# Two second biases folded into later operands, and the attention node passes reordered

## The edit

`h1` is stored without the second bias of layer 0. That bias is put into `bq`, `bk`, `bv` of layer 1 (through three small matmuls in the first join) and into `bo` of layer 1. For layer 1 its second bias is added to the rows of `x1` in the second edge pass, which reads `x1` and writes `x1b`; the last node pass reads `x1b`, and DVE adds it. POOL in the node passes only gathers. The lists of ACT and DVE in the node passes are new.

```diff
+        x1b = dram("x1b", NODES, D)
...
+        be2c, be2m = sb("be2c", [128, 1]), sb("be2m", [128, 128])
...
@@ join, vector @@
                     if k == 0:
+                        dve.tensor_scalar(be2m[:, :], ones[:, :], be2c[:, 0:1], None, ALU.mult).then_inc(s_wide, 1)
+                        dve.wait_ge(s_fold, 3)
+                        dve.tensor_tensor(bq[:, 1:2], bq[:, 1:2], banks[:, 4, 0:1], ALU.add).then_inc(s_folded, 1)
+                        dve.tensor_tensor(bk[:, 1:2], bk[:, 1:2], banks[:, 5, 0:1], ALU.add).then_inc(s_folded, 1)
+                        dve.tensor_tensor(bv[:, 1, :], bv[:, 1, :], banks[:, 6, 0:128], ALU.add).then_inc(s_folded, 1)
+                        dve.tensor_tensor(bo[:, 1, :], bo[:, 1, :], be2[:, 0, :], ALU.add).then_inc(s_folded, 1)
@@ join, tensor @@
+                    if k == 0:
+                        pe.matmul(banks[:, 4, 0:1], wq[:, 1, :], be2c[:, :], start=True, stop=True).then_inc(s_fold, 1)
+                        pe.matmul(banks[:, 5, 0:1], wk[:, 1, :], be2c[:, :], start=True, stop=True).then_inc(s_fold, 1)
+                        pe.wait_ge(s_wide, 1)
+                        pe.matmul(banks[:, 6, 0:128], be2m[:, :], wv[:, 1, :], start=True, stop=True).then_inc(s_fold, 1)
@@ edges, sync @@
+                    def load_x(g):
+                        if from_group(g, 2):
+                            sp.wait_ge(s_xst[g.u], g.h * 16)
+                        sp.dma_start(xr[g.u][0:g.P, :, :], rows_of(x1, g, D).rearrange("p (c f) -> p c f", c=T))\
+                          .then_inc(s_xl[g.u], 16)
+
+                    def store_x(g):
+                        sp.wait_ge(s_xa, g.n + 1)
+                        sp.dma_start(rows_of(x1b, g, D), xr[g.u][0:g.P, :, :].rearrange("p c f -> p (c f)"))\
+                          .then_inc(s_xst[g.u], 16)
+
+                    def step(g):
+                        if l == 1:
+                            if near(g, 0):
+                                load_x(g)
+                            if near(g, -1):
+                                store_x(near(g, -1))
+                        if near(g, 0):
+                            store(g)
@@ edges, vector @@
                             output(near(g, -1))
+                            if l == 1:
+                                shift(near(g, -1))
+                    def shift(g):
+                        P = g.P
+                        dve.wait_ge(s_xl[g.u], (g.h + 1) * 16)
+                        dve.tensor_tensor(xr[g.u][0:P, :, :], xr[g.u][0:P, :, :],
+                                          be2[0:P, 1, :].unsqueeze(1).to_broadcast([P, T, D]), ALU.add).then_inc(s_xa, 1)
@@ nodes, gpsimd @@
-                    def gain(g):
...
-                            pool.tensor_tensor(xb[0:P, :, :], xs[g.u][0:P, :, :],
-                                               be2[0:P, l, :].unsqueeze(1).to_broadcast([P, T, D]), ALU.add)\
-                                .then_inc(s_xb, 1)
...
-                        pool.tensor_tensor(to[0:P, :, :], sg[0:P, :, :], add, ALU.add).then_inc(s_o, 1)
@@ nodes, scalar @@
                     if last_layer:
-                        order = [(-2, norm1), (-6, norm3), (-2, scale), (-4, norm2), (-7, store), (-2, relu),
-                                 (-5, root3), (-1, root1), (-3, root2)]
+                        order = [(-2, norm1), (-7, store), (-4, norm2), (-2, scale), (-1, root1), (-6, norm3),
+                                 (-2, relu), (-5, root3), (-3, root2)]
                     else:
-                        order = [(-6, store), (-2, norm1), (-4, norm2), (-2, scale), (-1, root1), (-2, relu),
+                        order = [(-2, norm1), (-1, root1), (-5, store), (-2, scale), (-4, norm2), (-2, relu),
                                  (-3, root2)]
@@ nodes, vector @@
+                    def residual3(g):
+                        P = g.P
+                        dve.wait_ge(s_sg, g.n + 1)
+                        dve.wait_ge(s_xs[g.u], (g.h + 1) * 16)
+                        if from_group(g, 2):
+                            dve.wait_ge(N3.s_out, g.n - 1)
+                        dve.tensor_tensor(res[g.u][0:P, :, :], sg[0:P, :, :], xs[g.u][0:P, :, :], ALU.add).then_inc(s_o, 1)
...
-                    order = [(-2, rstd1), (-4, rstd2), (-3, residual), (-1, residual1),
-                             (-1, stats1), (-1, meanvar1), (-4, gain), (-3, stats2), (-3, meanvar2), (2, places)]
                     if last_layer:
-                        order = [(-2, rstd1), (-6, rstd3), (-4, rstd2), (-3, residual), (-5, stats3),
-                                 (-1, residual1), (-4, gain), (-3, stats2), (-1, stats1), (-5, meanvar3), (-1, meanvar1),
-                                 (-3, meanvar2), (2, places)]
+                        order = [(-2, rstd1), (-1, stats1), (-4, rstd2), (-5, residual3), (-6, rstd3), (-3, residual),
+                                 (2, places), (-1, meanvar1), (-5, stats3), (-4, gain), (-5, meanvar3), (-3, stats2),
+                                 (0, residual1), (-3, meanvar2)]
+                    else:
+                        order = [(-1, meanvar1), (-4, rstd2), (-3, residual), (0, residual1), (0, stats1),
+                                 (-3, stats2), (2, places), (-3, meanvar2), (-1, rstd1), (-4, gain)]
```

More of the change, by code:

```diff
@@ L326, in program @@
                       for l in range(LAYERS) for k in range(2)]
+            loads += [(be2c[:, :], a["ln2_b"][0, :].rearrange("(d a) -> d a", a=1))]
             loads += [(t[:, l, :], a[n][l, :].partition_broadcast(128)) for t, n in
@@ L857, in join @@
                 s_gat, s_scat = f_moved[k]
+                s_wide, s_fold, s_folded = sem("wide"), sem("fold"), sem("folded")
                 block = c2.enter_context(nc.Block())
@@ L1267, in edges @@
                 s_att, s_atT, s_wo, s_out = sem("att"), sem("atT"), sem("wo"), sem("out")
+                s_xl, s_xa, s_xst = pair("x_loaded"), sem("x_added"), pair("x_stored")
+                xr = [own(f"xr{u}", [128, T, D]) for u in range(2)] if l == 1 else None
                 s_gat = a_gathered[l]
@@ L1285, in store @@
                         sp.dma_start(sorted_rows(proj_rows, g), po[g.u][:, :, :]).then_inc(s_so[g.u], 16)
+                    def load_x(g):
[15 more added lines that the diff above has]
+                            store(g)
                     sp.dma_start(proj_rows[ZROW:ZROW + 128, :], bo[:, l, :]).then_inc(s_rest, 16)
-                    over_groups(sp, store)
+                    over_groups(sp, step, 1)
+                    if l == 1:
+                        for u in range(2):
+                            sp.wait_ge(s_xst[u], turns(u, 2) * 16)
                     for u in range(2):
@@ L1512, in nodes @@
                 r0, r1, y2T = (own(n, [128, 512]) for n in ("r0", "r1", "y2T"))
-                xo, sg, xb = (own(n, [128, T, D]) for n in ("xo", "sg", "xb"))
+                xo, sg = (own(n, [128, T, D]) for n in ("xo", "sg"))
                 res = [own(f"res{u}", [128, T, D]) for u in range(2)]
@@ L1522, in nodes @@
                 s_xt, s_h1T, s_w1, s_r0, s_r1 = sem("xt"), sem("h1T"), sem("w1"), sem("r0"), sem("r1")
-                s_w2, s_y2T, s_back, s_sg, s_o, s_xb = (sem(n) for n in ("w2", "y2T", "back", "sg", "o", "xb"))
+                s_w2, s_y2T, s_back, s_sg, s_o = (sem(n) for n in ("w2", "y2T", "back", "sg", "o"))
                 block = c2.enter_context(nc.Block())
                 PX, PR0, PR1, PF, PB = range(5)
-                out_ready = N3.s_out if last_layer else s_o
+                out_ready = N3.s_out if last_layer else s_sg
                 LAG = 7
@@ L1538, in _, with load_x, load_h @@
                 def _(sp):
+                    def load_x(g):
+                        if from_group(g, 2):
+                            sp.wait_ge(s_o, g.n - 1)
+                        sp.dma_start(xs[g.u][0:g.P, :, :], rows_of(x1b, g, D).rearrange("p (c f) -> p c f", c=T))\
+                          .then_inc(s_xs[g.u], 16)
+                    def load_h(g):
+                        if from_group(g, 2):
+                            sp.wait_ge(s_y, g.n - 1)
+                        sp.dma_start(hr[g.u][0:g.P, :, :], rows_of(table, g, D).rearrange("p (c f) -> p c f", c=T))\
+                          .then_inc(s_hr[g.u], 16)
                     def step(g):
+                        if last_layer and near(g, -5):
+                            load_x(near(g, -5))
                         if near(g, 0):
[L1541 to L1550, removed]
+                            load_h(g)
                     over_groups(sp, step, LAG)
@@ L1592, in step @@
                             gather(near(g, 1))
-                        if near(g, -4):
-                            gain(near(g, -4))
-                    over_groups(pool, step, LAG)
+                    over_groups(pool, step)
                 @block.tensor
@@ L1715, in gain @@
                         dve.wait_ge(N2.s_out, g.n + 1)
```

(19 more changed lines are left out.)

## The program it belongs to

```python
def _gt_layer(h, src, dst, Wq, bq, Wk, bk, Wv, bv, Wo, bo, W1, b1, W2, b2, g1, be1, g2, be2):
    Q = (h @ Wq + bq).reshape(n, H, DK)
    K = (h @ Wk + bk).reshape(n, H, DK)
    V = (h @ Wv + bv).reshape(n, H, DK)
    score = jnp.einsum('ehd,ehd->eh', K[src], Q[dst]) / np.sqrt(DK)
    score = jnp.exp(jnp.clip(score, -5.0, 5.0))
    wV = jax.ops.segment_sum(V[src] * score[:, :, None], dst, num_segments=n)
    z = jax.ops.segment_sum(score, dst, num_segments=n)
    attn = wV / (z[:, :, None] + 1e-06)
    h_att = attn.reshape(n, D) @ Wo + bo
    h = _layer_norm(h + h_att, g1, be1)
    ffn = jax.nn.relu(h @ W1 + b1) @ W2 + b2
    h = _layer_norm(h + ffn, g2, be2)
    return h
...
for l in range(L):
    h = _gt_layer(h, src, dst, Wq[l], ...)
...
x = _layernorm(x + _L1_gnn_ref(x, ...), axis=-1)
```

## Where the time went without the edit

| | us |
|---|---|
| median of 3 runs | 5569.4 (5557.16 to 5572.53) |
| profiled execution: its time, its span | 5555.88, 5554.2 |
| PE busy | 3973.5 (72%) |
| DVE busy | 3604.6 (65%) |
| ACT busy | 2585.2 (47%) |
| POOL busy | 3478.8 (63%) |
| DMA, mean | 113 GB/s, 626.53 MB |

### Profiler output for the unedited kernel

One profiled execution on the slowest core, in us unless ns is written; L12 is line 12 of the kernel. 1 busy time (PEld: TensorE's weight loads), 2 busy tenths in 40 slices (PEclk: granted clock), 3 DMA queues, 4 the chain that ended last, 5 costly groups with the idle time before them and its releaser, 6 DMA issues. The chain is left out here.

```text
span 5554.2 us, 86881 instructions
## 1 busy us (share of the span) xinstructions
PE 3973.5 (72%) x18851; PEld 2665.8 (48%) x18851; DVE 3604.6 (65%) x12419; ACT 2585.2 (47%) x6277; POOL 3478.8 (63%) x3574
## 2 busy tenths in 40 slices
PE   4588878866666777777677777677777766666665
PEld 2366757734344666666433333466666642222222
DVE  7888864468884555555488888455555547666666
ACT  2355534458882212222277777222222217777777
POOL 0077750067776777777566666677777756666665
PEclk9899985589998888888799999788988878888887
DMA  4344446656663333333333333233333333333333
GB/s 110 115 150 149 153 126 167 165 119 151 148 141 91 102 101 102 104 101 102 81 104 105 105 105 104 84 101 103 102 103 104 102 86 99 106 107 106 108 106 94
DMA packets 635825, 626.53 MB, mean 113 GB/s; under 512 B 116723, under 2 KB 472540, under 8 KB 635744
## 3 DMA queue, kind: packets, MB, share of 16 engines
q1 hardware_dynamic: 492426, 341.32, 21.6%
q0 software_dynamic: 101120, 207.49, 15.6%
q10 hardware_dynamic: 42198, 76.82, 3.8%
HBM read 363.35 MB, written 261.97 MB: 113 GB/s over the span
## 5 line engine op out<-in xcount | busy, mean ns | idle before, releaser
L1561 POOL DMA_INDIRECT n_ag<-proj_rows,n_node_at x784 | 750.5, 957 | 555.5 <-issue 284.5
L625 POOL DMA_INDIRECT edge_rows<-s_rows,s_place x392 | 380.5, 971 | 402.1 <-issue 397.2
L1614 PE MATMUL banks<-n_h1T,w 128*128 128x512 f32 (+1 forms) x784 | 512.6, 789 | 166.6 <-ACT n_h1T L1655 166.5
L1303 POOL DMA_INDIRECT a_hd<-x,a_ix x392 | 394.6, 1007 | 130.5 <-issue 125.0
L1303 POOL DMA_INDIRECT a_hd<-h,a_ix x392 | 391.7, 999 | 130.0 <-issue 121.5
L1086 POOL DMA_INDIRECT z_mg<-mean_rows,z_node_at x392 | 388.6, 991 | 130.9 <-issue 118.8
L1303 POOL DMA_INDIRECT a_hs<-x,a_ix x392 | 373.1, 952 | 143.1 <-issue 104.8
L1303 POOL DMA_INDIRECT a_hs<-h,a_ix x392 | 371.3, 947 | 125.7 <-issue 106.7
L1440 PE MATMUL banks<-ident,a_hs 128*128 128x128 f32 x784 | 160.6, 340 | 390.8 <-DMA a_hd<-x,a_ix 200.9
L1605 PE MATMUL banks<-ident,n_xh 128*128 128x128 f32 (+1 forms) x784 | 137.8, 302 | 411.9 <-ACT n_xh L1031 411.9
L1403 ACT ACTIVATE a_hsT<-banks 128x512 f32<-128x512 f32 x196 | 117.0, 597 | 643.4 <-PE banks L1440 643.4
(11 more groups left out here) (212 smaller groups left out, 10779.2 us busy)
## 6 DMA issues: line engine op xcount, KB each, us to landing
attn_rows<-a_ar SPq DMA_DIRECT2D x196, 272.0 KB
proj_rows<-a_po SPq DMA_DIRECT2D x196, 256.0 KB
m_rows<-edge_rows SPq DMA_DIRECT2D x98, 262.0 KB, 3.4
snap<-snapb SPq DMA_DIRECT2D x99, 256.0 KB
mean_rows<-m_mo SPq DMA_DIRECT2D x98, 258.0 KB, 3.3
s_past<-snap SPq DMA_DIRECT2D x98, 256.0 KB
s_rows<-in_edge_attr SPq DMA_DIRECT2D x97, 256.0 KB
z_xr<-in_x SPq DMA_DIRECT2D x97, 256.0 KB
```

What stands on the lines that cost most here:

```text
L625: pool.indirect_dma_start(edge_rows, bass.IndirectOffsetOnAxis(place[g.u][:, c:c + 1], 0), rows[g.u][:, c, :], None).then_inc(s_scat[g.u], 16)
L1303: pool.indirect_dma_start(to[g.u][:, c, :], None, table, bass.IndirectOffsetOnAxis(ix[g.u][:, c, k:k + 1], 0))\
L1561: pool.indirect_dma_start(ag[g.u][0:g.P, c, :], None, proj_rows, bass.IndirectOffsetOnAxis(at[g.u][0:g.P, c:c + 1], 0))\
L1614: pe.matmul(banks[:, bank, 0:W], w1[:, l, 128 * k:128 * (k + 1)], h1T[g.u][:, 0:W], start=True, stop=True).then_inc(s_w1, 1)
```

## On the chip

Change in run time: -7.5%.

The changed kernel takes 5146.1 us (median of 4 runs, 5142.25 to 5150.81) against 5566.5 us (median of 4): ratio 0.9247, 95% interval [0.9231, 0.9263], 420 us less. Forecast were 5370 us and a gain of 200 us. The profiled executions, 5554.2 and 5149.1 us, divide by passes as follows. A pass is taken from its first gather to the next pass's first gather, the last one to the end of the span; the us a group are the time from the first to the last start of the first residual add (the sum that ends in `n_y`), divided by 97.

The account below looks back on a forecast made before the run. It took ScalarE and VectorE with their waits to bound the node passes and GpSimd's gathers to pace edge pass 2. Gains of 93 + 130 less costs of 23 made 200 us less, 5370 us, range 5300 to 5460.

Parts of the forecast that it names:

- That wait goes: Node pass 2: VectorE's third statistics no longer wait for GpSimd's sum, 239.0 us in 71 groups, 3.4 us a group.
- ScalarE's need of 7.4 to 7.8 us in the last node pass: Node pass 2: ScalarE's busy time, 727.45 us, read as 7.4 to 7.8 us a group; VectorE comes to the same.
- with waits between them I expect 8.5 us: Node pass 2: a group falls from 9.9 to 8.5 us, 1.35 us less, about 130 us in all.
- The residual add of node pass 1: VectorE's add takes 1729 ns there, 674 ns in node pass 2; difference read as interference from GpSimd's bias add, which goes.
- Node pass 1, from 7.5 to 6.5 us a group, 93 us less: Node pass 1: VectorE needs about 5 us, ScalarE 5.4; with waits 6.5 us, about 0.95 less a group over 98 groups.
- The expected wait of ScalarE's scaling for TensorE's transposes: Node pass 1: the new list puts scaling right behind the first norm, so it should wait about 0.6 us.
- the 5.2 forecast: Node pass 1: GpSimd's four gathers need about 5.2 us a group.
- The cost of passing x1's rows through edge pass 2: Edge pass 2: the added load and store, 51 MB on top of 100 GB/s, allowed 20 us.
- 3 in the join: Join: 3 us allowed for the added matmuls.
- The way to end slower: Edge pass 2: added transfers delay gathers' landing 2.5 us a group, 245 us, giving 5615 us; slower by over 0.3%: 0.03.

Follow-up runs that it names:

- third norm as cover: GpSimd's adds gone, VectorE's lists of before; against the run with ScalarE's second norm early, scaling ahead of third norm, node pass 1's first root behind relu: 5367.3 us, ratio 0.9652.

## Review

### Why the prediction was right in direction and half as large as it should have been

**The main cause.** About two thirds of the gain come from the new order of work on ScalarE and VectorE, not from what left GpSimd. With GpSimd's adds gone and the lists of before the kernel took 5430.4 us, 130 us less; with the new lists and GpSimd's adds kept 5288.0 us, 272 us less; with both 5146.1 us, 420 us less. In the last node pass the old lists made ScalarE and VectorE take turns: VectorE's gain (the part that multiplies the second norm's output) waited for ScalarE's second norm, which stood behind the first norm, the third norm and the scaling, and ScalarE's roots waited for VectorE's aggregates behind the gain, a ring of 8.9 to 9.2 us a group that no add of GpSimd is part of. The gain's wait with the adds gone and the lists of before (waiter, what it waited for, us in 500, times, longest):

```profile
DVE n_sg L1750 <- ACT n_xo L1046: 92.1, 55, 2.0
```

The new lists put the second norm early and the third norm between scaling and relu, where it fills ScalarE's wait for TensorE's matmuls. With these two moves in ScalarE's list alone, the adds gone, that pass took 7.70 us a group, with all lists new 6.81, against 9.07.

**"That wait goes", the 3.4 us a group that VectorE's third statistics waited for GpSimd's sum in the last node pass.** This is the first step that failed. The wait went, and a wait for the second norm stood right behind it: with the adds gone alone the pass fell from 9.77 to 9.07 us a group, 0.7 us. The step took the longest wait for the only one. Exchanging only the third statistics and the first residual add in VectorE's list of the kernel before also ends that wait and left the pass at 10.06 us (5591.0 us in all): the same ring between ScalarE and VectorE, longer by 0.84 us, because an instruction of four elements in it then met GpSimd's adds (1017 ns on average instead of 179). The trace of the kernel before shows no wait of the gain for the second norm, it was hidden behind the wait for GpSimd; only the lists showed it.

**ScalarE's need of 7.4 to 7.8 us in the last node pass, "with waits between them I expect 8.5 us".** This is the second, and the mis-sized term of the sum: 130 us forecast, 289.5 measured, 160 of the 205 us by which the spans missed the forecast. Both its parts were wrong. The waits, 0.7 to 1.1 us: there are none, ScalarE is busy 500.00 of 500 us. The floor: I took ScalarE's busy time, but it works 6.81 us a group with the same instructions. In the kernel before it was busy 527.25 of 700 us, 7.36 us a group. Busy time counts the tail of each instruction that ends in a wait, 3.6 a group at about 0.1 us, and there the roots followed each other at 0.26 to 0.28 us instead of 0.19; what a full queue needs is the distance from start to start. In the kernel before the scaling took 0.76 us and the next one began 0.66 us after it, four activations of the first norm took 1.65 us and the next began 1.55 us after them. Rows in order of time, from a scaling on (start us, us), in the kernel before and then after:

```profile
4999.48 0.76 ACT L1655 ACTIVATE n_h1T<-banks,be,g 128x512 f32<-128x512 f32 x1
...
5000.14 1.48 ACT L1031 ACTIVATE n_xo<-banks,n_norm2nm,n_norm2rs 128x128 f32<-128x128 f32 x4
...
5006.37 1.65 ACT L1031 ACTIVATE n_xh<-n_y,n_norm1nm,n_norm1rs 128x128 f32<-128x128 f32 x4 [0.46 <-DVE n_norm1nm L1024]
...
5007.92 1.64 ACT L1031 ACTIVATE n_o<-n_res,n_norm3nm,n_norm3rs 128x128 f32<-128x128 f32 x4
```

```profile
4800.47 0.89 ACT L1683 ACTIVATE n_h1T<-banks,be,g 128x512 f32<-128x512 f32 x1
...
4801.13 0.41 ACT L1007 ACTIVATE n_norm1sd<-n_norm1mv,eps 128x4 f32<-128x4 f32 x1
4801.32 1.77 ACT L1046 ACTIVATE n_o<-n_res,n_norm3nm,n_norm3rs 128x128 f32<-128x128 f32 x4
...
4802.86 1.37 ACT L1692 ACTIVATE n_r<-banks,b 128x512 f32<-128x512 f32 x2
...
4804.02 0.40 ACT L1007 ACTIVATE n_norm3sd<-n_norm3mv,eps 128x4 f32<-128x4 f32 x1
...
4804.21 0.40 ACT L1007 ACTIVATE n_norm2sd<-n_norm2mv,eps 128x4 f32<-128x4 f32 x1
...
4804.40 1.75 ACT L1046 ACTIVATE n_xh<-n_y,n_norm1nm,n_norm1rs 128x128 f32<-128x128 f32 x4
...
4805.93 1.60 ACT L1046 ACTIVATE n_xo<-banks,n_norm2nm,n_norm2rs 128x128 f32<-128x128 f32 x4
...
4807.30 0.89 ACT L1683 ACTIVATE n_h1T<-banks,be,g 128x512 f32<-128x512 f32 x1
```

By the starts after: scaling 0.66, root 0.19, third norm 1.54, two relus 1.16, two roots of 0.19, first norm 1.53, second norm 1.37, from one scaling to the next 6.83 us, and 6.81 us a group over the pass. The single records are longer than before (0.89 us for the scaling), the distance to the next start is the same 0.66. The Trainium skill, page "ScalarE: Activation LUTs", section "What ACT_TABLE_LOAD costs", says that activations back to back overlap by about 93 ns; the 0.10 us in the rows of the kernel before agree.

**The residual add of node pass 1, 1729 ns read as interference from GpSimd's bias add.** Right: 0.68 us with the adds gone. But what costs is that some instruction of VectorE meets the add, and the lists choose which: with the adds kept and the new lists the residual add took 0.68 us too, and a four-element instruction took 1544 ns in its stead. The Trainium skill, page "SBUF — State Buffer", section "SBUF: two separate sides", says that a VectorE instruction with two inputs in SBUF and a GpSimd instruction that reads SBUF exclude each other for the whole instruction; by that rule whichever VectorE instruction of that kind meets the add pays, and the trace agrees in the main. A residual add that started at 3000.40 us, 0.43 us ahead of GpSimd's add of 1.28 us, took 2.27 us in the kernel before instead of 0.67, so it lost more than the add's own time; why is not shown. It names two-port modes of one-input instructions as well; the copy of indices that took 1.27 us beside an add may be such a case, its mode is not in the trace.

**Node pass 1, from 7.5 to 6.5 us a group, 93 us less.** It came to 6.07 us and 138 us less, so this term was half as large again as forecast. The adds gone alone took 70 us off that pass, the new lists alone 87 us. The expected wait of ScalarE's scaling for TensorE's transposes was there: 50.4 us in 82 groups, 0.61 us. ScalarE's own need was overrated in the same way as above. GpSimd's was underrated: it paces the pass now, with four gathers in 6.07 us, not the 5.2 forecast. Gathers of 0.95 us with 0.30 us of issue would take 5.0 us; the rest is that about half of them were held up by a two-input add or product of VectorE (0.75 us a group) and longer issue times between them.

**The cost of passing x1's rows through edge pass 2, 20 us, and 3 in the join.** The pass grew by 13.2 us, near the forecast by luck. Without the load, add and store of x1's rows it took 1067.5 us instead of 1071.8, and the kernel 5149.2 us, the same: they cost nothing that these runs resolve. 8.6 of the 13.2 us are longer gathers, 0.955 us instead of 0.944, and with the rows not passed they were as long (0.958); why stays open.

**The way to end slower, gathers held up in edge pass 2 by the added transfers.** It did not happen; the median gather took 0.955 us, and 0.958 without the transfers. The range, 5300 to 5460 us, was built around the wrong floor and put the new order of the lists at nothing beyond the waits that it named.

### What to carry to other kernels

Where engines run fixed lists, the largest wait shows one ring; before pricing its removal, follow the next one: take that wait out and read which wait then ends each step. A reordering is worth what the rings lose, and lists of different engines are a pair: with GpSimd's adds gone, ScalarE's new list with VectorE's old one cost node pass 1 2.7 us a group, the two new ones together saved 0.7. The floor of an engine is the distance from start to start of instructions that follow each other without a wait, not its busy time in a stretch with waits.

### What the runs showed of the hardware

GpSimd's indirect gather is held up by a two-input instruction of VectorE in SBUF that is already running when it starts. Node pass 1 after, in order of time:

```profile
3002.16 0.69 DVE L1750 TENSOR_TENSOR n_o<-n_xo,g 128x512 f32<-128x512 f32 x1
3002.22 1.47 POOL L1614 DMA_INDIRECT n_ag<-proj_rows,n_node_at  x1 [0.52 <-issue]
...
3003.99 0.95 POOL L1614 DMA_INDIRECT n_ag<-proj_rows,n_node_at  x1 [0.30 <-issue]
```

The gather that starts behind the product's start takes 1.47 us, the next, beside none, 0.95 us. Of the 329 gathers between 2800 and 3300 us, 155 started while such an add or product ran and took 1355 ns on average, 22 during which one started took 955 ns, and 152 beside none 954 ns (964 at most). With the adds gone and the lists of before, 76 gathers of the same window met one that started later, and took 953 ns. The Trainium skill, page "SBUF — State Buffer", section "Who interferes with whom", infers that a tensor_tensor of VectorE does not hold up the making of descriptors on GpSimd. For this gather, which reads its row numbers from SBUF (`n_node_at`), the rows say otherwise, with 1.47 against 0.95 us, and the measurement decides; for a transfer without row numbers no run here shows it. In the other direction a four-element instruction of VectorE grew from 0.16 to 1.27 us beside an add of GpSimd.

The granted clock of TensorE followed how the pass ran. In node pass 2 it was 0.82 with TensorE busy 347.69 of 500 us (the adds gone, lists of before), 0.95 with 352.82 (third norm as cover) and 1.00 with 385.76 (after). The stretches of 0.82 mix groups at 2.4 GHz, whose four big matmuls take 1.98 us, with groups at 1.2 GHz, where they take 3.4 to 3.8 us. It is a follower of the rings more than their cause. In the kernel before, between 4650 and 5480 us, the turns of node pass 2 (from first norm to first norm) whose four big matmuls took less than 2.1 us average 9.84 us (25 turns), those in which they took more than 3.2 us 9.80 us (41 turns): there the lower level cost nothing. In the ring between ScalarE and VectorE, with the adds gone and the lists of before, it cost 0.17 us (9.22 against 9.05), and 1.5 us where that ring was open but VectorE had its list of before (8.79 against 7.32). So the lower level was not what held the kernel before back in that pass, and it counts the more, the more the rings are open. What the pass would take at the lower level with all lists new was not seen: the four matmuls took 2.0 us in every group between 4550 and 5050 us. Why the level then stayed up is not shown.
